# Attention with two layer norms on eight cores: held-back bias additions, two probability transposes on TensorE, and x of the second group transposed in one piece

### Which function is being tuned?

```python
def attn(src, Wq, bq, Wk, bk, Wv, bv, Wo, bo):      # HEAD = 8, BLOCK = 64
    B, S, D = src.shape                             # 8, 2048, 1024
    q = (src @ Wq + bq).reshape(B, nb, bs, H, dk)   # nb = 32 blocks of bs = 64, dk = 128
    k = (src @ Wk + bk).reshape(B, nb, bs, H, dk)
    v = (src @ Wv + bv).reshape(B, nb, bs, H, dk)
    scores = jnp.einsum('bnqhd,bnkhd->bhnqk', q, k) * dk ** (-0.5)
    probs = jax.nn.softmax(scores, axis=-1)
    out = jnp.einsum('bhnqk,bnkhd->bnqhd', probs, v).reshape(B, S, D)
    return out @ Wo + bo

x = layernorm(x + attn(x, ...))
x = layernorm(x + jnp.einsum('bsi,oi->bso', x, jnp.sign(weight)))
```

### Which lines change?

`bias(t)` on GpSimd waits for pn of tile t (of tile 1, for tile 0) and so runs behind that tile's `softmax_out`. The additions for tiles 6 and 7 move into the loop with the stores. The probabilities of tiles 0 and 1 are transposed by TensorE and copied out by ScalarE, in place of the DMA. The four x tiles of group 1 are transposed in one piece before both halves of their q projection, and their evictions are mixed with those of the first q chunks.

```diff
--- before.py
+++ after.py
@@ -29,6 +29,7 @@
 S_AHEAD = 2
 F_BEHIND = 3
 Y_BEHIND = F_BEHIND + 1
+P_ON_PE = 2
 
 QK_IN_SLOT = {3: (24, 29), 4: (29, 34), 5: (34, 40), 7: (40, 45), 8: (45, 50), 9: (50, 56)}
 QK_FIRST = 2
@@ -58,11 +59,11 @@
 
     u = [("T", i) for i in range(8)]
     u += [("QK", n) for n in range(8)]
-    u += [("T", i) for i in range(8, 12)] + [("Q1", i) for i in range(4)]
-    u += [("T", i) for i in range(12, 16)] + [("Q1", i) for i in range(4, 8)]
+    u += [("T", i) for i in range(8, 16)]
+    u += [("Q1", i) for i in range(8)]
     u += [("QK", n) for n in range(8, 18)] + [("S", 0)] + [("QK", n) for n in range(18, 21)] + [("S", 1)]
     u += [("QK", n) for n in range(21, 24)]
-    u += [("V", 0), ("V", 1)]
+    u += [("P", 0)] + [("V", 0), ("V", 1)] + [("P", 1)]
     u += [("B", 0), ("B", 1)]
     for t in range(NT):
         first, rest = slot_chunks(t)
@@ -164,9 +165,10 @@
 
         pe_t, pe_qk, pe_q1, pe_b = sem("pe_t"), sem("pe_qk"), sem("pe_q1"), sem("pe_b")
         pe_v, pe_s, pe_a, pe_o, pe_f = sem("pe_v"), sem("pe_s"), sem("pe_a"), sem("pe_o"), sem("pe_f")
-        pe_w = sem("pe_w")
+        pe_w, pe_p = sem("pe_w"), sem("pe_p")
 
         act_t, act_qk, act_q1 = sem("act_t"), sem("act_qk"), sem("act_q1")
+        act_p = sem("act_p")
         act_v, act_exp, act_ao, act_sign = sem("act_v"), sem("act_exp"), sem("act_ao"), sem("act_sign")
         act_cen, act_sq, act_ln, act_rstd = sem("act_cen"), sem("act_sq"), sem("act_ln"), sem("act_rstd")
 
@@ -198,7 +200,7 @@
                 even, odd = {"T": (act_t, dve_t), "Q1": (act_q1, dve_q1)}[stage]
                 return (odd if i % 2 else even), i // 2 + 1
             return {"S": dve_sub, "B": dve_b, "V": act_v, "A": act_ao, "F": dve_z, "O": dve_r1,
-                    "W": act_sign}[stage], i + 1
+                    "W": act_sign, "P": act_p}[stage], i + 1
 
         def bank_of(stage, i):
             return pb[USE[stage, i] % 8]
@@ -300,6 +302,16 @@
                                       start=(k == 0), stop=(k == KC - 1))
                     mm.then_inc(pe_v, 1)
 
+            def p_transpose(t):
+                if t == 0:
+                    e.wait_ge(dve_idb, 1)
+                e.wait_ge(dve_pn, t + 1)
+                bank = take("P", t)[:, :].bitcast(BF16)
+                for h in range(H):
+                    mm = e.transpose(bank[:, h * 128:(h + 1) * 128],
+                                     pn[t % 2][:, h * 128:(h + 1) * 128], ident_bf[:, :])
+                mm.then_inc(pe_p, 1)
+
             def bo_effective():
                 e.wait_ge(d_wo, 16)
                 e.wait_ge(dve_bvr, 1)
@@ -313,7 +325,10 @@
 
             def attn_out(t):
                 e.wait_ge(act_v, 2 * t + 2)
-                e.wait_ge(d_pT[t % 2], 16 * (t // 2 + 1))
+                if t < P_ON_PE:
+                    e.wait_ge(act_p, t + 1)
+                else:
+                    e.wait_ge(d_pT[t % 2], 16 * (t // 2))
                 for hf in range(2):
                     bank = take("A", 2 * t + hf)
                     for c in range(4):
@@ -359,9 +374,9 @@
             for t in range(4):
                 transpose_x(t)
             q0()
+            for t in range(4, 8):
+                transpose_x(t)
             for half in range(2):
-                transpose_x(4 + 2 * half)
-                transpose_x(5 + 2 * half)
                 q1_half(half)
             for n in range(8, 18):
                 qk(n)
@@ -371,7 +386,9 @@
             scores(1)
             for n in range(21, 24):
                 qk(n)
+            p_transpose(0)
             v(0)
+            p_transpose(1)
             bo_effective()
             for t in range(NT):
                 first, rest = slot_chunks(t)
@@ -436,6 +453,10 @@
                     e.wait_ge(dve_pn, t)
                 e.activation(pe_[:, :], sc[:, :], AF.Exp, scale=SCALE).then_inc(act_exp, 1)
 
+            def p_evict(t):
+                e.wait_ge(pe_p, t + 1)
+                e.copy(pT[t % 2][:, :], bank_of("P", t)[:, :].bitcast(BF16)).then_inc(act_p, 1)
+
             def ao_evict(t):
                 if t >= 2:
                     e.wait_ge(pe_o, 2 * (t - 1))
@@ -480,11 +501,15 @@
             for t in range(4):
                 x_evict(t)
             e.wait_ge(dve_bcol, 12)
-            for n in range(0, 8, 2):
-                qk_evict(n)
+            qk_evict(0)
+            qk_evict(2)
+            qk_evict(4)
+            x_evict(4)
+            qk_evict(6)
+            x_evict(5)
+            x_evict(6)
+            x_evict(7)
             for half in range(2):
-                x_evict(4 + 2 * half)
-                x_evict(5 + 2 * half)
                 q1_evict(4 * half)
                 q1_evict(4 * half + 2)
             for n in range(8, 18, 2):
@@ -494,7 +519,9 @@
             qk_evict(20)
             qk_evict(22)
             exp(1)
+            p_evict(0)
             v_evict(0)
+            p_evict(1)
             for t in range(NT):
                 first, rest = slot_chunks(t)
                 ao_evict(t)
@@ -597,10 +624,12 @@
             def softmax_out(t):
 
                 e.wait_ge(dve_rec, t + 1)
-                if t >= 2:
-                    e.wait_ge(d_pT[t % 2], 16 * (t // 2))
+                if t < 2:
+                    e.wait_ge(dve_set, 1)
+                elif t < 2 + P_ON_PE:
+                    e.wait_ge(pe_p, t - 1)
                 else:
-                    e.wait_ge(dve_set, 1)
+                    e.wait_ge(d_pT[t % 2], 16 * (t // 2 - 1))
                 for b in range(2):
                     ps_ = slice(b * BL, (b + 1) * BL)
                     op = e.tensor_tensor(
@@ -653,11 +682,15 @@
             e.tensor_copy(ident_bf[:, :], ident[:, :]).then_inc(dve_idb, 1)
             for t in range(4):
                 x_evict(t)
-            for n in range(1, 8, 2):
-                qk_evict(n)
+            qk_evict(1)
+            qk_evict(3)
+            qk_evict(5)
+            x_evict(4)
+            qk_evict(7)
+            x_evict(5)
+            x_evict(6)
+            x_evict(7)
             for half in range(2):
-                x_evict(4 + 2 * half)
-                x_evict(5 + 2 * half)
                 q1_evict(4 * half + 1)
                 q1_evict(4 * half + 3)
             for n in range(9, 18, 2):
@@ -729,8 +762,6 @@
             e.wait_ge(dve_brt, 1)
             for bh, base in ((bq_h, 0), (bk_h, 32), (bv_h, 64)):
                 e.dma_start(brt[base:base + 8, :], bh.rearrange("(p f) -> p f", p=8)).then_inc(d_b, 16)
-            p_transpose(0)
-            p_transpose(1)
             x_transpose(8)
             for t in range(NT):
                 if t < 7:
@@ -769,6 +800,7 @@
 
             def bias(t):
                 e.wait_ge(d_x[t % NR], 16 * (t // NR + 1))
+                e.wait_ge(dve_pn, max(t, 1) + 1)
                 e.tensor_tensor(row[t % NR][:, :], row[t % NR][:, :], bo_bc[:, :], ALU.add).then_inc(gp_bias, 1)
 
             for t in range(4):
@@ -791,9 +823,9 @@
                 wf_stage(i)
             e.wait_ge(dve_b, 2)
             bias(0)
+            bias(1)
             wf_stage(4)
             wf_stage(5)
-            bias(1)
             bias(2)
             wf_stage(6)
             wf_stage(7)
@@ -801,18 +833,16 @@
             x_stage(12)
             x_stage(13)
             bias(4)
+            x_stage(14)
             bias(5)
-            x_stage(14)
-            bias(6)
-            bias(7)
             x_stage(15)
             for t in range(NT):
                 store(t)
                 if 1 <= t and t - 1 + NR < NT:
                     e.wait_ge(d_y[t - 1], 16)
                     x_load(t - 1 + NR)
-                if 2 <= t and t - 2 + NR < NT:
-                    bias(t - 2 + NR)
+                if t + 6 < NT:
+                    bias(t + 6)
             for i in range(NR):
                 e.wait_ge(d_y[i], 16 * ((NT - 1 - i) // NR + 1))
```

### What did one profiled run look like?

One profiled execution on the slowest core, in us unless ns is written; L12 is line 12 of the kernel. 1 busy time (PEld: TensorE's weight loads), 2 busy tenths in 40 slices (PEclk: granted clock), 3 DMA queues, 4 the chain that ended last, 5 costly groups with the idle time before them and its releaser, 6 DMA issues.

```text
span 354.1 us, 5693 instructions; the slowest of 8 cores (351.1 to 354.1 us)
## 1 busy us (share of the span) xinstructions
PE 313.7 (89%) x1872; PEld 158.3 (45%) x1872; DVE 164.9 (47%) x335; ACT 152.8 (43%) x261; POOL 72.1 (20%) x82
## 2 busy tenths in 40 slices
PE   0898899997999359799999999999999999998960
PEld 0646774443455124344444444444444444444420
DVE  4404312364299953406153447152343677654560
ACT  0404221221367072564534574535446655565450
POOL 7910000001067800000010312030301233300011
PEclk9999999999899959999999999999999999999996
DMA  5999999999259464311343343233330546532332
GB/s 129 214 194 257 167 162 158 186 184 150 44 91 165 72 100 81 59 25 67 61 148 61 106 118 111 54 120 59 120 60 25 154 151 148 121 62 86 89 122 118
DMA packets 53645, 40.76 MB, mean 115 GB/s; under 512 B 43224, under 2 KB 43248, under 8 KB 53616
## 3 DMA queue, kind: packets, MB, share of 16 engines
q0 software_dynamic: 11328, 29.89, 37.3%
q1 hardware_dynamic: 42288, 10.50, 17.2%
HBM read 34.09 MB, written 8.39 MB: 120 GB/s over the span
## 4 chain that ended last, share of the span: by engine, by line
PE 77%; DMA 7%; DVE 6%; issue 6%; ACT 1%; POOL 0%; DVEq 0%; ACTq 0%; POOLq 0%; SPq 0%
PE pb L268 21%; PE pb L353 16%; PE pb L298 14%; PE pb L331 13%; DMA pT<-pn 5%; PE pb L251 4%; PE pb L237 4%; DVE pn L606 3%; DMA row<-x 2%; PE pb L321 2%; PE pb L224 2%; PE pb L286 1%; DVE row L618 1%; DVE ssum L588 1%; DVE xfm L537 1%
## 5 line engine op out<-in xcount | busy, mean ns | idle before, releaser
L298 PE MATMUL pb<-wv_sb,xfm 128*128 128x512 bf16 x256 | 61.7, 397 | 0.0
L331 PE MATMUL pb<-wo_sb,ao 128*128 128x512 bf16 x256 | 58.0, 379 | 1.9 <-ACT ao L444 1.9
L353 PE MATMUL pb<-swt_sb,cT 128*128 128x512 bf16 x256 | 57.4, 379 | 1.9 <-ACT swt_sb L476 1.9
L268 PE MATMUL pb<-xfm,wk_sb 128*128 128x512 bf16 x256 | 56.7, 379 | 0.0
L772 POOL TENSOR_TENSOR row<-row,bo_bc 128x1024 f32<-128x1024 f32 x16 | 37.6, 2364 | 67.6 <-DVE bo_bc L563 67.4
L768 POOL DMA_DIRECT2D y<-row x16 | 8.8, 553 | 185.5 <-DVE row L648 185.5
L648 DVE TENSOR_SCALAR row<-row,nmz,rstd 128x1024 f32<-128x1024 f32 x16 | 13.0, 812 | 65.4 <-ACT rstd L472 65.1
L606 DVE TENSOR_TENSOR pn<-pexp,rden 64x512 bf16<-64x512 bf16 x32 | 39.7, 1242 | 0.9 <-DVE rden L594 0.3
L353 PEld LDWEIGHTS pb<-swt_sb,cT 128*128 128x128 bf16 x256 | 25.0, 98 | 32.0 <-issue 2.1
L298 PEld LDWEIGHTS pb<-wv_sb,xfm 128*128 128x128 bf16 x256 | 25.5, 102 | 29.5 <-issue 5.1
L268 PEld LDWEIGHTS pb<-xfm,wk_sb 128*128 128x128 bf16 x256 | 24.9, 98 | 29.6
(11 more groups left out here) (57 smaller groups left out, 288.4 us busy)
## 6 DMA issues: line engine op xcount, KB each, us to landing
row<-x POOLq DMA_DIRECT2D x16, 512.0 KB, 5.6
y<-row POOLq DMA_DIRECT2D x16, 512.0 KB, 3.0
wq_sb<-wq POOLq DMA_DIRECT2D x8, 256.0 KB, 13.1
wk_sb<-wk POOLq DMA_DIRECT2D x1, 2048.0 KB, 33.9
wv_sb<-wv POOLq DMA_DIRECT2D x1, 2048.0 KB, 46.0
wo_sb<-wo POOLq DMA_DIRECT2D x1, 2048.0 KB, 58.6
stg<-x POOLq DMA_DIRECT2D x8, 256.0 KB, 33.0
wst<-wf POOLq DMA_DIRECT2D x8, 256.0 KB, 35.2
```

Of the source, the lines that this page charges most:

```text
L268: mm = e.matmul(bank[:, :], wt[:, k * D + m * 128: k * D + (m + 1) * 128], xfm[g % 2][:, k * 512:(k + 1) * 512], start=(k == 0), stop=(k = ...
L298: mm = e.matmul(bank[:, :], xfm[g % 2][:, k * 512 + j * 128: k * 512 + (j + 1) * 128], wv[:, k * D + hf * 512: k * D + (hf + 1) * 512], st ...
L331: mm = e.matmul(bank[:, :], ao[t % 2][:, k * 128:(k + 1) * 128], wo[:, k * D + hf * 512: k * D + (hf + 1) * 512], start=(k == 0), stop=(k ...
L353: mm = e.matmul(bank[:, :], cT[t % NCT][:, k * 128:(k + 1) * 128], swt[:, k * D + hf * 512: k * D + (hf + 1) * 512], start=(k == 0), stop= ...
```

### How long did it take before?

| | before |
|---|---|
| median of 3 runs | 354.48 us (354.26 to 355.82) |
| the profiled execution: its time / span of its slowest core | 355.67 us / 354.1 us |
| spans of the 8 cores | 351.1 to 354.1 us |
| TensorE matmuls busy | 313.7 us (89%) |
| VectorE / ScalarE / GpSimd busy | 164.9 / 152.8 / 72.1 us |
| TensorE, share of the chain that ended last | 77% |
| transfer pT<-pn, share of that chain | 5% |

### What did the forecast say?

TensorE was taken to set the kernel's end, with gains only in its earlier waits. Savings of 9.8 + 2.6 + 0.6 + 2.9 + 2.5 = 18.4 us off 354.5 us, plus 0.9 us, gave 337.0 us, range 334.0 to 342.0.

### Did it help?

The edit saved 1.6% of the run time.

The changed kernel took 349.56 us (median of 4 runs, 348.57 to 349.89) against 355.0 us for the kernel before: a ratio of 0.9835, 95% interval [0.9802, 0.9868]. The gain of 5.4 us is clear of the noise, but it is less than the 2% from which a kernel is called faster here, where 17.5 us and "faster" had been forecast; the time lies outside the range of 334 to 342 us. The profiled execution took 349.89 us; its slowest core (core 1) has a span of 348.4 us.

A forecast was written before the change was run, and what follows sets the result against it.

The forecast's parts named there:

- The wait in slot 3: TensorE's 9.76 us wait for pT of tile 3; holding each bias until pn is written was to save 9.8 us.
- the forecast for the bias waits: Biases held until pn is written: 9.8 us of wait in slot 3, 2.6 us slow restart, 0.6 us for tile 2.
- the last term of the sum: Slots 2 and 3: 0.9 us added for a new short wait for pT, its transfers sharing queues with loads.
- VectorE's long multiplications: Writing pn of tiles 3 and 2: 12.9 and 4.9 us surplus, read as VectorE and GpSimd excluding each other.
- Slot 0: Transposing on TensorE removes the pT wait and slow v group, 3.9 us, adds about 1 us: minus 2.9 us.
- The q projection of the second group: Its two halves wait 2.7 us for xfm; transposing in one piece overlaps evictions with transposes: minus 2.5 us.
- Tile 2: TensorE's wait of 0.6 us for tile 2 was to go once biases are held back until pn is written.
- slow restart: After the wait in slot 3, TensorE's eight matmuls and the v matmuls run slower than usual: 2.6 us to be saved.

### Why was the prediction wrong?

**The main cause.** The wait in slot 3 was not won: it changed its reason. TensorE begins the slot of tile 3 with that tile's transposed probabilities, pT; VectorE writes the probabilities, pn, and a DMA transposes them. Before, pn of tile 3 was ready only at 123.9 us, because VectorE's multiplication stood still during GpSimd's bias additions; the transfer into pT then took 3.24 us. After, pn is ready at 105.0 us, but the transfer takes 13.63 us, and TensorE waits 8.47 us instead of 9.76 us. The transfer is slow because GpSimd issues the loads of x tiles 12 and 13 at the moment the transfer starts (107.44 and 107.47 us). With these loads held until pT has landed, and nothing else changed, the transfer took 6.09 us, the wait was 0.94 us, and the ratio to the kernel before was 0.9496 (0.9835 in the first runs, without the hold), which on 354.5 us is 336.6 us, close to the forecast time. With the last two weight loads held instead, on the chip of that run, the transfer still took 11.71 us and the ratio was 0.972. In the kernel before, the bias waits with held x loads and without the transposing parts came to a ratio of 0.966, some 12 us; the forecast for the bias waits was 13.0 us. So the gain was there to be had, but not by the bias waits alone.

**The step that failed** is the last term of the sum: 0.9 us for a new short wait for pT in slots 2 and 3, because its transfers share the queues with weight and x loads. It measured 8.47 us, and so the 9.8 us of wait in slot 3 that the forecast took off did not come off. That traffic would lengthen the transfer was foreseen, and sized at a tenth; only the queue is not shared: the transposes run in queue q1 and the loads in q0, both on the same 16 DMA engines. The price was in the trace of the kernel before: the chain of waits there has the transfer of tile 0, beside the prologue's loads (from 75 to 87.7 us loads took 76.1% of the DMA engines' time), and that of tile 3, which starts after 3 us in which the DMA engines moved nothing (start us, us, what):

```profile
74.99 12.74 DMA pT<-pn
...
124.03 3.24 DMA pT<-pn
```

Of this transfer the forecast used only the 2.25 us that TensorE waited for it in slot 0. Read as the cost of a transfer beside loads, the 12.74 us give the size of what followed. The order of GpSimd's program showed that loads would be there: the two stand right behind the bias of tile 3, and a wait for pn put on that bias has them issued some 2.4 us after pn, one bias addition later, which is when the transfer starts. Before the change the same loads were issued while VectorE stood still, and were through when the transfer came:

```profile
111.69 1.12 POOL L764 DMA_DIRECT2D stg<-x  x2
...
117.41 0.57 POOL L764 DMA_DIRECT2D stg<-x  x1
118.00 4.64 POOL L772 TENSOR_TENSOR row<-row,bo_bc 128x1024 f32<-128x1024 f32 x2
```

**What the stall was.** The forecast read VectorE's long multiplications as VectorE and GpSimd's bias additions excluding each other, and that was right. With the bias waits, pn of tiles 2 and 3 takes 1.39 us instead of 6.26 and 14.28 us; with the waits taken out again and the rest of the change kept, 6.26 and 14.34 us are back. The Trainium skill, "SBUF — State Buffer", section "Who interferes with whom", says that a VectorE instruction with two inputs in SBUF contends with a GpSimd instruction that reads SBUF, and calls the contention an exclusive lock. The trace agrees: the first multiplication of tile 3 takes 13.57 us, across five bias additions, where 0.69 us is the median.

**Slot 0**, where TensorE now transposes the probabilities of tiles 0 and 1 itself, was forecast at 2.9 us net: a wait of 2.25 us and a slow group of 1.6 us removed, about 1 us of transposes added. Slot 1 begins at 93.76 us instead of 98.53 us; 1.56 us of these 4.77 us come from the q projection, so slot 0 and the transposes gave 3.2 us. This was right.

**The q projection of the second group**, with its four x tiles transposed in one piece, was forecast at 2.5 us and gave 1.56 us (the k projection starts at 48.66 us instead of 50.22 us). The 2.7 us of waits for evicted x are gone, but with all transposes in front, the last x tile is needed earlier than it lands, which costs 0.89 us of waiting for its load, and the transposes began 0.37 us later in this run (30.10 us, before 29.73 us).

**Tile 2** was forecast at 0.6 us. Its wait for pT is gone, and slot 2 begins 9.48 us after slot 1 instead of 10.23 us. But inside slot 2 TensorE now waits 0.70 us for ao, which ScalarE copies out, and this gives the gain back.

**Where the 5.7 us of the span come from** (354.1 us before, 348.4 us after, each on its slowest core). Up to the start of slot 2 the gain is 5.5 us (103.24 us, before 108.76 us), where 6.0 us had been forecast: 4.8 us of it up to slot 1, with the transposing parts, and 0.7 us from tile 2. From there to the start of slot 4 only 0.3 us are added (147.23 us, before 153.03 us), where 12.4 us (9.8 of wait and 2.6 of slow restart) less 0.9 us had been forecast: the 11.2 us missing there are nearly all of the 11.8 us by which the 5.7 us fall short of the forecast 17.5 us. Of the slow restart, the v matmuls behind the wait did get 1.3 us faster (4.54 us instead of 5.85 us). But the matmuls with the last weight in slot 3 lost 1.7 us: it took 5.30 us at a mean granted clock of 0.67, where before it took 3.61 us at 1.00 (the full level of 2.4 GHz), behind a wait of 1.95 us in both. Why the clock fell there is not shown.

**What is not settled.** How much each part is worth alone: the bias waits alone came to a ratio of 0.985 and the transposing parts alone to 0.983, and the two together to 0.9835 on one chip and 0.975 on another, with intervals as wide as the differences. Nor did a run show why loads stretch this transfer fourfold inside the DMA engines. The view of the DMA queues after the change, from 111 to 115 us (packets, MB, share of 16 engines; the transposes are q1, the loads q0), shows only that loads take most of the time:

```profile
q0 software_dynamic: 149, 0.27, 84.4%
q1 hardware_dynamic: 334, 0.09, 38.0%
```

From 111 to 115 us with the x loads held, the transposing queue moves 0.71 MB:

```profile
q1 hardware_dynamic: 2818, 0.71, 120.6%
q8 instruction: 1, 0.02, 1.6%
q0 software_dynamic: 4, 0.00, 0.1%
```

On average a packet of the transposes thus took 0.38 x 16 x 4 us / 334 = 0.073 us beside the loads and 1.206 x 16 x 4 us / 2818 = 0.027 us without them; a load packet took 0.36 us. The Trainium skill, "DMA: Bandwidth & Descriptors", section "Queues, rings and completion order", says that each DMA engine takes turns between its queues packet by packet. Small transpose packets that wait behind large load packets would fit that; the totals here don't show the turns themselves. Nor can it be the whole of it. From 118 to 120 us after the change, just before pT of tile 3 lands, hardly a load is moving:

```profile
q1 hardware_dynamic: 387, 0.10, 199.4%
q0 software_dynamic: 11, 0.02, 7.2%
```

Yet a transpose packet took 1.994 x 16 x 2 us / 387 = 0.165 us there. That the x loads make the transfer late is shown; how they do it stays open.

### What carries over to other kernels?

A wait put on one instruction moves everything behind it in that engine's program: list what it issues next, and ask which transfer starts at about the same time. Price a transfer on the critical path by one in the trace that runs beside the same kind of traffic (12.74 us here), not by the median (3.2 us). When a stall is removed, look also at what the stall had kept apart: here it had let the x loads finish first, and holding these loads by one semaphore wait brought the gain that removing the stall alone did not.

### What did the runs show of the hardware that was not expected?

A DMA transpose of 0.26 MB that lands in 3.24 us with no load under way took 13.63 us, 11.71 us and 12.74 us beside loads on GpSimd's queue, and 6.09 us when the only loads still under way were two of 0.26 MB each, issued 3 to 4 us earlier. VectorE's blocked multiplication did not get in between GpSimd's additions: it took 13.57 us, although GpSimd spent 1.1 us and 0.6 us of that issuing loads between them.
